# Attention scores of four heads in four 32-row groups of TensorE, with Q stored once

## The chip, the cores and the metric

The kernel runs on one Trainium2 chip, on all 8 cores; each core computes one of eight batch elements and the cores exchange nothing. The metric is the device time of the slowest core, in microseconds (us), as the median of several runs.

## The reference

Four transformer-like layers on x (8 x 128 tokens x 128 channels, float32). Layers 0 to 2 have 16 heads of 8 channels. Per layer: a normalisation with scale and shift from a condition vector, self attention, a second normalisation, cross attention over 77 context tokens, a third, and an MLP. Cut to the attention that the change touches:

```
q = (h @ w_q + b_q).reshape(B, L, 16, 8)
scores = einsum('bqhd,bkhd->bhqk', q, k) / sqrt(8)
scores = where(mask, scores, very negative)      # layers 0 and 2 only, in some of the attentions
attn = softmax(scores, axis=-1)                  # layer 1's cross attention: over its 16 largest scores
o = einsum('bhqk,bhkd->bqhd', attn, v).reshape(B, L, 128) @ w_o + b_o
x = x + gate * o
```

Layer 1's self attention works in two windows of 64 tokens, after a shift by 32. Layer 2's self attention rotates q and k by position (rope) and has a 128 x 128 mask. Layer 3 is an attention over the context with one head of 128 channels, followed by a router over three experts.

## The kernel before

The work is a list of eleven phases (`PHASES`, L31): SELF, CROSS, GELU for layer 0; WINDOW, TOP, GLU for layer 1; ROPE, CROSS, GELUT for layer 2; PROTO, EXPERTS for layer 3. Below they are phase 0 to phase 10. Each engine has its own program, written out in order, that walks over these phases; semaphores (`Event`, counted per phase) join them. There is no planner: the order of each engine's queue is the order of its Python block. Everything stays on chip; all loads are issued by SyncE (SP) ahead of time, L443 to L457, in the order: FIRST, two pieces of W0, two key masks (77 bytes each, one partition), the self mask, the rest of W0, ROWS_BC (rows that are broadcast to 128 partitions), the context CT, router_b (3 numbers broadcast to 128 partitions), W1, TABLES, W2, W3.

A phase with heads (0, 1, 3, 4, 6, 7) goes like this. VectorE (DVE) takes the statistics, GpSimd (POOL) the power for `rstd` (L474), DVE writes XN, TensorE (PE) transposes it (L859), DVE scales it to HT. PE projects q (and k, v in phases 0, 3, 6), L861 to L890. The channels lie on the partitions, so chunk c of four heads (`NCH` = 4 chunks, `CH` = 4 heads) lies on partitions 32c to 32c+31. The keys are laid out four times side by side by `mask_heads` (L1214), each copy with the channels of one head of every chunk kept and the others zero (`KM` for own keys, `KMC` for context keys), so that one matmul gives the scores of the four heads of a chunk in one PSUM bank.

Before, Q goes into `QZ` [128, 4 chunks, 128 queries], which is cleared once by a memset (L466). ScalarE (ACT) writes chunk c by its own instruction on its 32 partitions (`copy_q`, L574, the instruction at L585): four in phases 0, 1 and 3, three in phase 4 (whose chunk 0 takes another way, below). In phase 6 POOL writes them by four additions (`rope_sums`, L532). The score matmul of chunk c (`scores`, L917; L938, in the window phase L935) contracts over all 128 partitions: the other 96 rows of QZ[:, c] are zero. PE waits for chunk c's own count of `qz_ready`. Ahead of the scores, `add_masks` (L895) writes masks into the banks: in phases 1 and 7 a product of one row of ones with one row of key mask for each chunk (L911), in phase 6 a 128 x 128 product (L914).

In phase 7 all chunks, and in phase 4 chunk 0, go by a product of weights and keys that was prepared a phase earlier (`setup_qk` L832, its matmuls at L838 contract over 32 rows, chunk c on rows 32c to 32c+31 into bank c); their scores are HT against QKC (L922).

The softmax of a chunk follows when its scores are done: DVE takes the negated maxima (`maxima`, L1292); ACT takes the exponentials, for the first chunks (`BY_HEAD`: 0, 1, 2 in phases 0 and 6; 0, 1 in phases 1, 3, 7) head by head with the maximum as bias (L624), for the others after DVE has subtracted the maximum (L1298) in one instruction (L628). Then PE transposes (L956, L963), ACT or DVE copies to PT, PE multiplies with the values (L987, window: L979), copies, transposes (L993), sums, normalises (L1371), transposes (L997) and projects (L1003); DVE adds the result to X (L1390), the last instruction of the phase. In phase 4 (TOP) DVE finds the 16 largest of every row in place of the maximum (L1305, L1311, L1318, L1324), chunks 0 and 1 first, then 2 and 3.

Two more things matter. In phase 0 DVE reads the rows (`read_rows`, L1233) between copies that the attention needs, and waits there for ROWS_BC and router_b to land (L1231). And PE's program holds matmuls of zeros (`idle`, L738, counts in `IDLE`, L110) at places where PE would wait.

Of the kernel before, what the change touches and what calls it, by code (L numbers as in the profile page):

```python
# [13 lines left out]
P = 128  # L14
CORES = 8
# [161 lines left out]
def build(nc, first, x, ctx_t, tables, rows, router_row, key_mask0, key_mask2, self_mask, w_dram, out):  # L177
# [4 lines left out]
    with ctx:  # L182
# [16 lines left out]
        router_b = sb("router_b", [P, NE])  # L199
        key_mask_u = sb("key_mask_u", [1, 2, NC], u8)  # L200
        key_mask_b = sb("key_mask_b", [1, 2, NC], bf16)
        self_mask_u = sb("self_mask_u", [P, P], u8)
        self_mask_b = sb("self_mask_b", [P, P], bf16)
        ident_b = sb("ident_b", [P, P], bf16)
        ones_b = sb("ones_b", [1, P], bf16)
        ones_f = sb("ones_f", [1, P])
# [29 lines left out]

        QZ = sb("QZ", [P, NCH, P])
        KM = sb("KM", [P, CH, P])
# [109 lines left out]
        rope_sum = event("rope_sum", (ROPE,))  # L348
        qz_ready = event("qz_ready", HEADS, NCH)
        km_ready = event("km_ready", OWN_KV, 2)  # L350
# [90 lines left out]
        def _(sp):  # L441
# [3 lines left out]
            sp.dma_start(W[0][:, W0_QKV:W0_FIRST], w_dram[0][:, W0_QKV:W0_FIRST]).then_inc(loaded["w0_qkv"], 16)  # L445
            sp.dma_start(key_mask_u[:, 0, :], key_mask0).then_inc(loaded["masks"], 16)
            sp.dma_start(key_mask_u[:, 1, :], key_mask2).then_inc(loaded["masks"], 16)
            sp.dma_start(self_mask_u[:, :], self_mask).then_inc(loaded["masks"], 16)
# [14 lines left out]
        def _(pool):  # L463
            pool.memset(zero_b[:, :], 0.0).then_inc(zeros_ready, 1)  # L464
            pool.memset(minus_half[:, :], -0.5).then_inc(consts_ready, 1)
            pool.memset(QZ[:, :, :], 0.0).then_inc(consts_ready, 1)  # L466
            pool.memset(VW[:, :, :, :], 0.0).then_inc(consts_ready, 1)
# [64 lines left out]
            def rope_sums(p):  # L532

                pool.wait_ge(rope_mult.sem, rope_mult.count(p, 2))
                for c in range(NCH):
                    lo, hi = 32 * c, 32 * c + 32
                    pool.tensor_tensor(QZ[lo:hi, c, :], rope_q[lo:hi, 0, :], rope_q[lo:hi, 1, :],  # L537
                                       ALU.add).then_inc(qz_ready.sem, 1)

                pool.wait_ge(qz_ready.sem, qz_ready.count(p, NCH))  # L540

# [21 lines left out]
        def _(act):  # L563
# [10 lines left out]
            def copy_q(p):  # L574

                kind, l = PHASES[p], LAYER[p]
                act.wait_ge(q_proj.sem, q_proj.count(p))
                if p == 0:
                    act.wait_ge(consts_ready, 3)
# [154 lines left out]
        def _(pe):  # L734
# [156 lines left out]

            def score_parts(p, c):
                return [(0, CH // 2), (CH // 2, CH)] if c == 0 and PHASES[p] in (SELF, WINDOW) else [(0, CH)]

            def add_masks(p):  # L895

                kind, n = PHASES[p], nk(PHASES[p])
                if p in QK_AT:

                    pe.wait_ge(qk_ready, qk_products(p))  # L900
                if kind in (CROSS, ROPE):
                    pe.wait_ge(masks_ready, 4)
                if qk_chunks(p) and has_query_bias(p):
                    pe.wait_ge(qk_ready, qk_products(p))
                    pe.matmul(bank(0, 0, CH * n), ones_f[:, :], key_terms[:, :, :], start=True, stop=False)
# [11 lines left out]
            def scores(p, c):  # L917
                kind, n = PHASES[p], nk(PHASES[p])
                if c < qk_chunks(p):
                    pe.wait_ge(h_ready.sem, h_ready.count(p))  # L920
                    pe.wait_ge(qk_ready, qk_products(p))
                    pe.matmul(bank(c, 0, CH * n), HT[:, :], QKC[:, c, :, :], start=False,  # L922
                              stop=True).then_inc(s_done.sem, 1)
                    return
                pe.wait_ge(qz_ready.sem, qz_ready.count(p, c + 1))
                if c == 0 and kind in CTX:
                    wait_setup(pe, kv_read, p)

                halves = score_parts(p, c)
                for i, (h0, h1) in enumerate(halves):  # L930
                    if c == 0 and kind in OWN_KV:
                        pe.wait_ge(km_ready.sem, km_ready.count(p, 2 * (i + 1) // len(halves)))
                    if kind == WINDOW:
                        for at in (0, WIN):
                            ins = pe.matmul(PS[at:at + WIN, c, h0 * n:h1 * n], QZ[:, c, at:at + WIN],  # L935
                                            KM[:, h0:h1, at:at + n], start=True, stop=True, skip_group_check=True)
                    else:
                        ins = pe.matmul(bank(c, h0 * n, h1 * n), QZ[:, c, :], keys_of(p)[:, h0:h1, 0:n],  # L938
                                        start=kind not in (CROSS, ROPE), stop=True)
                ins.then_inc(s_done.sem, 1)  # L940

# [123 lines left out]
            for p, kind in enumerate(PHASES):  # L1065
# [12 lines left out]
                if kind in HEADS:  # L1078
# [3 lines left out]
                    idle(IDLE["keys"].get(kind, 0))  # L1082
                    for c in range(NCH):
                        scores(p, c)
                    if kind == TOP:
# [39 lines left out]
        def _(dve):  # L1125
# [4 lines left out]
            def value_pads():  # L1130

                for v in [V, *VC]:
                    dve.memset(v[:, :, HD + 1:], 0.0)
                    dve.memset(v[:, :, HD:HD + 1], 1.0)
                dve.wait_ge(consts_ready, 3)
                for t in range(2):
# [400 lines left out]
def pack(inputs):  # L1537
# [9 lines left out]
    def parts(m, *which):  # L1547
# [42 lines left out]
        x=np.ascontiguousarray(a("x")[b]), ctx=np.ascontiguousarray(a("ctx_1024")[b].T),  # L1590
        key_mask0=np.ascontiguousarray(a("mask_BxS2_bf0")[b:b + 1]),
        key_mask2=np.ascontiguousarray(a("mask_BxS2_bf1")[b:b + 1])) for b in range(CORES)]
    return shared, own
# [16 lines left out]
```

## Time and profile before

| what | us |
|---|---|
| median of 3 runs | 132.83 |
| lowest and highest run | 132.32, 134.9 |
| span of the profiled execution, its slowest core (core 1) | 132.1 |
| spans of its 8 cores | 125.1 to 132.1 |
| PE, DVE, ACT, POOL busy on core 1 | 111.6, 78.9, 61.7, 24.2 |

The profiled span of 132.1 runs from the first to the last instruction of core 1; the median of the runs lies 0.7 above it. Times in the rows count from the start of the span of the core named. PEclk is the granted TensorE clock: 1.00 is 2.4 GHz and 0.50 is 1.2 GHz. The same program takes 125.1 us on one core and 132.1 on another, so the slowest core's own history matters as much as the shares of busy time.

### The profile page before, as it was taken

The numbers are of one execution on the slowest core, as the hardware profiler recorded it, in microseconds if no ns is written. First come the engines' busy times: TensorE is split into PE (matmuls) and PEld (weight loads), VectorE is DVE, ScalarE is ACT, GpSimd is POOL, SyncE is SP. The second block draws the span as 40 slices with busy tenths as digits, with TensorE's granted clock in tenths as the row PEclk, the third lists the DMA queues.
The fourth block names the chain that finished last, engine by engine and source line by source line (L and its number), as shares of the span: only waits on it lengthen the run. The fifth ranks groups of instructions, "written<-read, shape, count | busy, mean of one in ns | idle before, by whom it ended". The sixth has DMA issues, their size and how long they took to land.

```text
span 132.1 us, 2189 instructions; the slowest of 8 cores (125.1 to 132.1 us)
## 1 busy us (share of the span) xinstructions
PE 111.6 (85%) x738; PEld 69.0 (52%) x738; DVE 78.9 (60%) x322; ACT 61.7 (47%) x184; POOL 24.2 (18%) x46
## 2 busy tenths in 40 slices
PE   7799709999988997899966989967998998897991
PEld 2366405656654473565213556653465654585970
DVE  6568334245836378546999546747874684464362
ACT  4569500045862849303609451820970095471740
POOL 5100017110002209020082004018500100201000
PEclk9999975556999999999999999999999999999998
DMA  4698399999000000000000000000000000000000
GB/s 90 127 250 293 90 344 304 350 348 385 37 0 0 5 0 0 0 0 5 0 2 0 0 0 0 5 0 0 0 0 0 7 0 2 2 0 0 5 0 20
DMA packets 2032, 8.83 MB, mean 67 GB/s; under 512 B 612, under 2 KB 1380, under 8 KB 1380
## 3 DMA queue, kind: packets, MB, share of 16 engines
q1 hardware_dynamic: 1876, 8.62, 20.6%
q8 instruction: 6, 0.10, 0.3%
q10 hardware_dynamic: 144, 0.07, 0.2%
q14 instruction: 6, 0.05, 0.1%
HBM read 8.61 MB, written 0.07 MB: 66 GB/s over the span
## 4 chain that ended last, share of the span: by engine, by line
PE 27%; issue 20%; DVE 10%; ACT 6%; POOL 5%; POOLq 1%; DVEq 0%; ACTq 0%
PE PS L1025 2%; PE PS L738 2%; DVE left_a L1311 2%; PE PS L1017 2%; PE PS L1009 2%; PE PS L1058 1%; DVE top8a L1305 1%; ACT E L638 1%; ACT E L624 1%; ACT PT L645 1%; PE PS L859 1%; DVE left_b L1324 1%; POOL rstd L474 1%; POOL QZ L537 1%; ACT QZ L585 1%
## 5 line engine op out<-in xcount | busy, mean ns | idle before, releaser
L738 PE MATMUL PS<-zero_b 128*128 128x512 bf16 x70 | 24.4, 435 | 2.4 <-POOL zero_b L464 0.9
L624 ACT ACTIVATE E<-PS,MX 128x128 f32<-128x128 f32 (+2 forms) x48 | 12.0, 366 | 10.4 <-DVE MX L1292 10.3
L474 POOL TENSOR_TENSOR rstd<-var_eps,minus_half 128x1 f32<-128x1 f32 x10 | 5.5, 551 | 60.7 <-DVE var_eps L1149 60.7
L1292 DVE TENSOR_REDUCE MX<-PS 128x4 f32<-128x512 f32 (+2 forms) x20 | 11.0, 551 | 6.5 <-PE PS L938 6.1
L738 PEld LDWEIGHTS PS<-zero_b 128*128 128x128 bf16 x70 | 7.7, 126 | 10.7 <-issue 3.7
L585 ACT ACTIVATE QZ<-PS,FIRST 32x128 f32<-32x128 f32 x15 | 5.4, 359 | 15.1 <-PE PS L869 10.7
L956 PE MATMUL PS<-FIRST,E 128*77 128x128 f32 (+1 forms) x66 | 10.3, 282 | 2.3 <-ACT E L624 1.5
L956 PEld LDWEIGHTS PS<-FIRST,E 128*77 128x77 f32 (+1 forms) x66 | 7.4, 144 | 7.0 <-ACT E L624 4.1
L572 ACT ACT_TABLE_LOAD x8 | 10.3, 1283 | 0.1
L993 PE MATMUL PS<-FIRST,OT 128*128 128x128 f32 x24 | 5.1, 319 | 3.9 <-DVE OT L1348 3.9
L938 PE MATMUL PS<-KM,QZ 128*128 128x512 f32 (+1 forms) x18 | 7.4, 555 | 1.2 <-DVE KM L1219 0.9
L1154 DVE TENSOR_SCALAR XN<-X,mean_var,rstd 128x128 f32<-128x128 f32 x10 | 3.8, 383 | 6.7 <-POOL rstd L474 6.7
L1390 DVE TENSOR_TENSOR X<-XP,PS 128x128 f32<-128x128 f32 x7 | 2.0, 287 | 9.3 <-PE PS L1003 6.2
L660 ACT ACTIVATE ONT<-PS 128x128 f32<-128x128 f32 (+2 forms) x7 | 1.7, 262 | 12.0 <-PE PS L997 12.0
L645 ACT ACTIVATE PT<-PS 77x512 f32<-77x512 f32 (+2 forms) x10 | 5.9, 594 | 1.6 <-PE PS L956 1.6
L993 PEld LDWEIGHTS PS<-FIRST,OT 128*128 128x128 f32 x24 | 2.9, 149 | 5.8 <-DVE OT L1348 4.1
L938 PE MATMUL PS<-KMC,QZ 128*128 128x308 f32 x14 | 5.8, 572 | 0.0
L859 PE MATMUL PS<-FIRST,XN 128*128 128x128 f32 x10 | 3.3, 332 | 2.6 <-DVE XN L1154 2.5
L938 PEld LDWEIGHTS PS<-KM,QZ 128*128 128x128 f32 x18 | 3.3, 189 | 4.3 <-issue 2.2
L1344 DVE COPY PT<-PS 128x512 f32<-128x512 f32 (+2 forms) x8 | 4.9, 618 | 1.0 <-PE PS L956 0.9
L638 ACT ACTIVATE E<-PS,MX 128x77 f32<-128x77 f32 x16 | 3.9, 326 | 2.8 <-DVE left_a L1311 2.7
L1172 DVE TENSOR_SCALAR HT<-PS,PRM 128x128 f32<-128x128 f32 (+2 forms) x9 | 3.5, 394 | 2.9 <-PE PS L859 2.9
(231 smaller groups left out, 234.4 us busy)
## 6 DMA issues: line engine op xcount, KB each, us to landing
W<-in_w SPq DMA_DIRECT2D x1, 2052.5 KB, 27.6
W<-in_w SPq DMA_DIRECT2D x1, 1920.0 KB, 18.8
W<-in_w SPq DMA_DIRECT2D x1, 1600.0 KB, 21.9
W<-in_w SPq DMA_DIRECT2D x1, 1088.0 KB, 8.3
ROWS_BC<-in_rows SPq DMA_DIRECT2D x1, 1088.0 KB, 12.2
W<-in_w SPq DMA_DIRECT2D x1, 192.0 KB, 4.2
W<-in_w SPq DMA_DIRECT2D x1, 128.0 KB, 3.3
TABLES<-in_tables SPq DMA_DIRECT2D x1, 128.0 KB, 18.3
```

The lines of the kernel that those rows point to most:

```text
L474: pool.tensor_tensor(rstd[:, :], var_eps[:, :], minus_half[:, :], ALU.pow).then_inc(rstd_done.sem, 1)
L572: act.activation(table_probe[:, 3 + p:4 + p], table_probe[:, 0:1], func)
L585: ins = act.activation(QZ[lo:hi, c, :], PS[lo:hi, BQ, 0:P], ACT.Identity, bias=vcol(l, "q" if kind in CTX else "qkv", 0, 1, lo, hi))
L624: ins = act.activation(dst[:, j, :], bank(c, j * n, j * n + n), ACT.Exp, bias=MX[:, c, j:j + 1])
L638: ins = act.activation(E1[:, c, j, :], bank(c, j * NC, j * NC + NC), ACT.Exp, bias=MX[:, c, j:j + 1])
L645: act.activation(dst, src, ACT.Copy).then_inc(pt_ready[c].sem, 1)
L738: pe.matmul(bank(at, 0, 512), zero_b[:, :].broadcast_to([P, P]), zero_b[:, :].broadcast_to([P, 512]), start=True, stop=True)
L938: ins = pe.matmul(bank(c, h0 * n, h1 * n), QZ[:, c, :], keys_of(p)[:, h0:h1, 0:n], start=kind not in (CROSS, ROPE), stop=True)
L956: ins = pe.transpose(bank(BT[c], j * P, j * P + P, n), E[:, c, j, 0:n], ident)
L993: pe.transpose(bank(c, P, 2 * P), OT[:, c, :], ident).then_inc(ot_done.sem, 1)
L1292: dve.tensor_reduce(MX[:, c, :], bank(c, 0, CH * n).rearrange("p (h k) -> p h k", h=CH), AX.X, ALU.max, negate=True).then_inc(max_done.sem, 1)
L1344: dve.tensor_copy(dst, src).then_inc(pt_ready[c].sem, 1)
```

## The change

Q is stored once, as QT [128, 128], by one instruction (ACT in phases 0, 1, 3, 4; POOL in phase 6). The scores of chunk c contract over the 32 partitions of its own heads, which puts the four chunks into four row groups of the array. In phases 0 and 3 the order is half by half over all chunks (heads 0 and 1 of every chunk, then 2 and 3), where only chunk 0 was split before. The row of ones and the key masks now lie on all 128 partitions, so that the mask product of chunk c uses row 32c; both key masks are loaded with a broadcast to 128 partitions. The memset of QZ goes.

```diff
-        key_mask_u = sb("key_mask_u", [1, 2, NC], u8)
-        key_mask_b = sb("key_mask_b", [1, 2, NC], bf16)
+        key_mask_u = sb("key_mask_u", [P, 2, NC], u8)
+        key_mask_b = sb("key_mask_b", [P, 2, NC], bf16)
-        ones_b = sb("ones_b", [1, P], bf16)
+        ones_b = sb("ones_b", [P, P], bf16)
-        QZ = sb("QZ", [P, NCH, P])
+        QT = sb("QT", [P, P])
...
-            sp.dma_start(key_mask_u[:, 0, :], key_mask0).then_inc(loaded["masks"], 16)
-            sp.dma_start(key_mask_u[:, 1, :], key_mask2).then_inc(loaded["masks"], 16)
+            sp.dma_start(key_mask_u[:, 0, :], key_mask0.partition_broadcast(P)).then_inc(loaded["masks"], 16)
+            sp.dma_start(key_mask_u[:, 1, :], key_mask2.partition_broadcast(P)).then_inc(loaded["masks"], 16)
...
-            pool.memset(QZ[:, :, :], 0.0).then_inc(consts_ready, 1)
...
-                for c in range(NCH):
-                    lo, hi = 32 * c, 32 * c + 32
-                    pool.tensor_tensor(QZ[lo:hi, c, :], rope_q[lo:hi, 0, :], rope_q[lo:hi, 1, :],
-                                       ALU.add).then_inc(qz_ready.sem, 1)
-
-                pool.wait_ge(qz_ready.sem, qz_ready.count(p, NCH))
+                pool.tensor_tensor(QT[:, :], rope_q[:, 0, :], rope_q[:, 1, :], ALU.add).then_inc(q_ready.sem, 1)
...
-                for c in range(qk_chunks(p), NCH):
-                    lo, hi = 32 * c, 32 * c + 32
-                    if l == 2:
-                        ins = act.activation(QZ[lo:hi, c, :], PS[lo:hi, BQ, 0:P], ACT.Copy)
-                    else:
-                        ins = act.activation(QZ[lo:hi, c, :], PS[lo:hi, BQ, 0:P], ACT.Identity,
-                                             bias=vcol(l, "q" if kind in CTX else "qkv", 0, 1, lo, hi))
-                    ins.then_inc(qz_ready.sem, c + 1 if c == qk_chunks(p) else 1)
+                act.activation(QT[:, :], bank(BQ, 0, P), ACT.Identity,
+                               bias=vcol(l, "q" if kind in CTX else "qkv")).then_inc(q_ready.sem, 1)
...
-                        m = key_mask_b[0:1, 0 if LAYER[p] == 0 else 1, :]
-                        pe.matmul(bank(c, 0, CH * n), ones_b[:, :], m.unsqueeze(1).broadcast_to([1, CH, n]),
+                        at = 0 if c < qk_chunks(p) else 32 * c
+                        m = key_mask_b[at:at + 1, 0 if LAYER[p] == 0 else 1, :]
+                        pe.matmul(bank(c, 0, CH * n), ones_b[at:at + 1, :], m.unsqueeze(1).broadcast_to([1, CH, n]),
...
+            def scores_of_heads(p, c, h0, h1):
+
+                kind, n, lo = PHASES[p], nk(PHASES[p]), 32 * c
+                if kind == WINDOW:
+                    for at in (0, WIN):
+                        ins = pe.matmul(PS[at:at + WIN, c, h0 * n:h1 * n], QT[lo:lo + 32, at:at + WIN],
+                                        KM[lo:lo + 32, h0:h1, at:at + n], start=True, stop=True, skip_group_check=True)
+                    return ins
+                return pe.matmul(bank(c, h0 * n, h1 * n), QT[lo:lo + 32, :], keys_of(p)[lo:lo + 32, h0:h1, 0:n],
+                                 start=kind not in (CROSS, ROPE), stop=True)
+
+            def scores(p):
+                kind, first = PHASES[p], qk_chunks(p)
+                if first:
+                    pe.wait_ge(h_ready.sem, h_ready.count(p))
+                    pe.wait_ge(qk_ready, qk_products(p))
+                    for c in range(first):
+                        scores_of_keys(p, c)
+                    if first == NCH:
+                        return
+                pe.wait_ge(q_ready.sem, q_ready.count(p))
+                if kind in CTX:
+                    wait_setup(pe, kv_read, p)
+                halves = [(0, CH // 2), (CH // 2, CH)] if kind in (SELF, WINDOW) else [(0, CH)]
+                for i, (h0, h1) in enumerate(halves):
+                    if kind in OWN_KV:
+                        pe.wait_ge(km_ready.sem, km_ready.count(p, 2 * (i + 1) // len(halves)))
+                    for c in range(first, NCH):
+                        ins = scores_of_heads(p, c, h0, h1)
+                        if h1 == CH:
+                            ins.then_inc(s_done.sem, 1)
```

`scores_of_keys` is the old matmul of HT against QKC. The event `qz_ready` (four counts a phase) becomes `q_ready` (one), and the waits for `consts_ready` count one less.

## Rows read from the trace of the kernel before

**Rows 1.** Cores: span and mean granted clock of two of the eight

```profile
core 0: 125.1 us, clock 1.000
core 1: 132.1 us, clock 0.944
```

**Rows 2.** Waits of core 1: who waited for whom, total, times, longest

```profile
DVE GATES L1233 <- DMA router_b<-in_router_row: 4.3, 1, 4.3
```

**Rows 3.** Windows of core 1: length, busy of PE, PEld, DVE, ACT, POOL, PEclk, DMA

```profile
15.00:18.40 3.40, 0.63 (x11) 0.24 (x5) 0.00 (x0) 0.56 (x2) 0.00 (x0) 0.99 0.59 218
18.40:32.00 13.60, 12.31 (x37) 7.29 (x38) 5.72 (x21) 3.01 (x11) 3.79 (x6) 0.50 1.00 346
```

**Rows 4.** Timeline, DVE's last instruction of phases 0 and 1, on core 0

```profile
19.32 0.29 DVE L1390 TENSOR_TENSOR X<-XP,PS 128x128 f32<-128x128 f32 x1 [1.41 <-PE PS L1003]
31.91 0.29 DVE L1390 TENSOR_TENSOR X<-XP,PS 128x128 f32<-128x128 f32 x1 [1.41 <-PE PS L1003]
```

**Rows 5.** The same two instructions on core 1

```profile
22.79 0.29 DVE L1390 TENSOR_TENSOR X<-XP,PS 128x128 f32<-128x128 f32 x1 [1.86 <-PE PS L1003]
38.82 0.29 DVE L1390 TENSOR_TENSOR X<-XP,PS 128x128 f32<-128x128 f32 x1 [1.41 <-PE PS L1003]
```

**Rows 6.** Timeline of core 1 late in phase 6: four 32-row products in four groups

```profile
84.59 0.80 PE L838 MATMUL PS<-KMC,W 32*128 32x308 f32 x8
```

**Rows 7.** Timeline of core 1, phase 7: four 128-row products of the same width

```profile
104.13 2.34 PE L922 MATMUL PS<-QKC,HT 128*128 128x308 f32 x8
```

**Rows 8.** Timeline of core 1, phase 0: exponentials of three chunks

```profile
9.51 3.21 ACT L624 ACTIVATE E<-PS,MX 128x128 f32<-128x128 f32 x12 [0.49 <-DVE MX L1292]
```

**Rows 9.** Timeline of core 1, phase 1

```profile
27.57 1.20 PE L911 MATMUL PS<-key_mask_b,ones_b 1*128 1x308 bf16 x4
27.68 1.51 ACT L585 ACTIVATE QZ<-PS,FIRST 32x128 f32<-32x128 f32 x4 [5.91 <-PE PS L869]
...
28.71 3.96 PE L938 MATMUL PS<-KMC,QZ 128*128 128x308 f32 x8
...
30.65 2.00 ACT L624 ACTIVATE E<-PS,MX 128x77 f32<-128x77 f32 x8 [1.46 <-DVE MX L1292]
...
34.11 0.46 ACT L628 ACTIVATE E<-D 128x308 f32<-128x308 f32 x1
```

**Rows 10.** Timeline of core 0, phase 1

```profile
23.17 2.34 PE L938 MATMUL PS<-KMC,QZ 128*128 128x308 f32 x8
```

**Rows 11.** Timeline of core 1, phase 3

```profile
47.91 1.52 ACT L585 ACTIVATE QZ<-PS,FIRST 32x128 f32<-32x128 f32 x4 [2.19 <-PE PS L876]
...
49.22 1.29 DVE L1292 TENSOR_REDUCE MX<-PS 128x4 f32<-128x256 f32 x3
...
49.45 0.56 ACT L607 ACTIVATE VW<-PS 64x128 f32<-64x128 f32 x2
...
50.03 1.75 ACT L624 ACTIVATE E<-PS,MX 128x64 f32<-128x64 f32 x8
```

**Rows 12.** Timeline of core 1, phase 4: DVE's first search, chunks 0 and 1

```profile
61.37 1.46 DVE L1305 MAX8 top8a<-PS 128x8 f32<-128x77 f32 x8 [0.79 <-PE PS L922]
```

**Rows 13.** Timeline of core 1, phase 6

```profile
89.39 2.16 POOL L537 TENSOR_TENSOR QZ<-rope_q 32x128 f32<-32x128 f32 x4 [2.97 <-DVE rope_q L1282]
89.55 1.17 DVE L1219 TENSOR_TENSOR KM<-k_roped,FIRST 128x256 f32<-128x256 f32 x2
...
90.86 3.67 PE L938 MATMUL PS<-KM,QZ 128*128 128x512 f32 x8 [0.93 <-DVE KM L1219]
```

**Rows 14.** Timeline of core 1: SP's issue of two loads (start, time of the issue)

```profile
4.24 0.43 SPq L452 DMA_DIRECT2D CT<-in_ctx  x1
4.71 1.35 SPq L453 DMA_DIRECT2D router_b<-in_router_row  x1
```

**Rows 15.** The page's DMA issues: size, us from issue to landing

```profile
CT<-in_ctx SPq DMA_DIRECT2D x1, 38.5 KB, 12.0
...
router_b<-in_router_row SPq DMA_DIRECT2D x1, 1.5 KB, 13.9
```

More of the change, by code:

```diff
@@ L348, in build @@
         rope_sum = event("rope_sum", (ROPE,))
-        qz_ready = event("qz_ready", HEADS, NCH)
+        q_ready = event("q_ready", HEADS)
         km_ready = event("km_ready", OWN_KV, 2)
@@ L577, in copy_q @@
                 act.wait_ge(q_proj.sem, q_proj.count(p))
-                if p == 0:
-                    act.wait_ge(consts_ready, 3)
-                for c in range(qk_chunks(p), NCH):
-                    lo, hi = 32 * c, 32 * c + 32
-                    if l == 2:
-                        ins = act.activation(QZ[lo:hi, c, :], PS[lo:hi, BQ, 0:P], ACT.Copy)
-                    else:
-                        ins = act.activation(QZ[lo:hi, c, :], PS[lo:hi, BQ, 0:P], ACT.Identity,
-                                             bias=vcol(l, "q" if kind in CTX else "qkv", 0, 1, lo, hi))
-                    ins.then_inc(qz_ready.sem, c + 1 if c == qk_chunks(p) else 1)
+                act.activation(QT[:, :], bank(BQ, 0, P), ACT.Identity,
+                               bias=vcol(l, "q" if kind in CTX else "qkv")).then_inc(q_ready.sem, 1)
             def copy_qk(p):
@@ L890, in project @@
                 ins.then_inc(v_proj.sem, 1)
-            def score_parts(p, c):
-                return [(0, CH // 2), (CH // 2, CH)] if c == 0 and PHASES[p] in (SELF, WINDOW) else [(0, CH)]
             def add_masks(p):
@@ L915, in add_masks, with scores_of_keys @@
                                   self_mask_b[:, :].unsqueeze(1).broadcast_to([P, CH, P]), start=True, stop=False)
-            def scores(p, c):
-                kind, n = PHASES[p], nk(PHASES[p])
-                if c < qk_chunks(p):
+            def scores_of_keys(p, c):
+                n = nk(PHASES[p])
+                pe.matmul(bank(c, 0, CH * n), HT[:, :], QKC[:, c, :, :], start=False, stop=True).then_inc(s_done.sem, 1)
+            def scores_of_heads(p, c, h0, h1):
[7 more added lines that the diff above has]
+                                 start=kind not in (CROSS, ROPE), stop=True)
@@ L920, in scores @@
+            def scores(p):
+                kind, first = PHASES[p], qk_chunks(p)
+                if first:
                     pe.wait_ge(h_ready.sem, h_ready.count(p))
                     pe.wait_ge(qk_ready, qk_products(p))
[L922 to L926, printed above, removed]
+                    for c in range(first):
[4 more added lines that the diff above has]
+                if kind in CTX:
@@ L927, in scores @@
                     wait_setup(pe, kv_read, p)
-                halves = score_parts(p, c)
+                halves = [(0, CH // 2), (CH // 2, CH)] if kind in (SELF, WINDOW) else [(0, CH)]
                 for i, (h0, h1) in enumerate(halves):
-                    if c == 0 and kind in OWN_KV:
+                    if kind in OWN_KV:
                         pe.wait_ge(km_ready.sem, km_ready.count(p, 2 * (i + 1) // len(halves)))
[L933 to L939, printed above, removed]
@@ L940, in scores @@
-                ins.then_inc(s_done.sem, 1)
+                    for c in range(first, NCH):
+                        ins = scores_of_heads(p, c, h0, h1)
+                        if h1 == CH:
+                            ins.then_inc(s_done.sem, 1)
             def transposes(p, c):
@@ L1082, in _ @@
                     idle(IDLE["keys"].get(kind, 0))
-                    for c in range(NCH):
-                        scores(p, c)
+                    scores(p)
                     if kind == TOP:
@@ L1134, in value_pads @@
                     dve.memset(v[:, :, HD:HD + 1], 1.0)
-                dve.wait_ge(consts_ready, 3)
+                dve.wait_ge(consts_ready, 2)
                 for t in range(2):
@@ L1590, in pack @@
         x=np.ascontiguousarray(a("x")[b]), ctx=np.ascontiguousarray(a("ctx_1024")[b].T),
-        key_mask0=np.ascontiguousarray(a("mask_BxS2_bf0")[b:b + 1]),
-        key_mask2=np.ascontiguousarray(a("mask_BxS2_bf1")[b:b + 1])) for b in range(CORES)]
+        key_mask0=np.ascontiguousarray(a("mask_BxS2_bf0")[b]),
+        key_mask2=np.ascontiguousarray(a("mask_BxS2_bf1")[b])) for b in range(CORES)]
     return shared, own
```

## The prediction

> **What bounds the kernel now.** First the cores: the same program takes 125.1 us on core 0 and 132.1 on core 1 [rows 1], and the time of a run is that of the slowest. So the first question is what core 1 has that core 0 has not. The waits of core 1 answer half of it: DVE stands 4.3 us for the landing of router_b, in phase 0, where it reads the rows between the attention's copies [rows 2]. The windows answer the other half: in the 3.4 us up to 18.40 PE is busy for 0.63, and then the granted clock is 0.50, 1.2 GHz, for 13.6 us, up to 32.0, though PE is busy for 12.31 of them [rows 3]. What that costs is read from phase 1, from the end of one addition to X to the end of the next: 32.20 - 19.61 = 12.59 us on core 0 [rows 4], 39.11 - 23.08 = 16.03 on core 1 [rows 5]. The excess is 3.44 us over the 8.9 us of the phase that ran at the lower level (23.08 to 32.0): 0.39 us lost for each microsecond at 1.2 GHz. A late DMA and a clock that fell after PE stood idle make nearly all of the 7 us between the cores. Within the phases the bound changes from engine to engine; I go to each place where scores are made and ask who is late there.
>
> **What four row groups are worth to PE.** The trace of before has the case: four products of 32 rows each, 308 columns wide, in four row groups and four banks, all eight matmul instructions (an fp32 product is two) within 0.80 us [rows 6]. Four such products over 128 rows, one after the other, take 2.34 [rows 7]. So the scores of a phase shrink to 0.80/2.34 = 0.34 of their time, but a single chunk isn't done sooner: all four come together, about when the first came before. PE gets time back; the first maximum does not start earlier for it.
>
> **Phase 0: 0.** ACT makes the exponentials of three chunks in 3.21 us without a break, 1.07 a chunk, from 9.51 on [rows 8]. PE makes a chunk of this width in 3.67/4 = 0.92 (phase 6, same shapes) [rows 13]. ACT is the slower, so scores that come all at once wait for ACT. The three ACT instructions saved (1.1 us) lay in the time in which ACT would wait for the first maximum. On core 1 the phase ends with the 4.3 us wait for router_b anyway [rows 2], which hides any change of up to 4.3 us. Bounds 0 and 0.
>
> **Phase 1: -1.0 on core 1, -0.1 at full clock.** On core 1 this phase ran at 1.2 GHz. The masks take PE from 27.57 to 28.77, the scores 28.71 to 32.67, the first exponential starts at 30.65, 1.94 after the first score matmul, and the last L628 starts at 34.11 [rows 9]. After the change the masks shrink by 0.34 to some 0.4 us, to 28.0; QT is ready after one of the four ACT instructions, 27.68 + 0.38 = 28.06. The scores start at 28.1, the first exponential at 28.1 + 1.94 = 30.0. Then ACT isn't held up by late chunks any more: its own work up to the last L628 is 2.00 + 0.46 for the other L628 and about 0.57 for the copy between them, 3.03, so this starts at 33.1 and not at 34.11: 1.0 us. At full clock the four chunks take 2.34 on core 0 [rows 10], 0.58 each, against 1.0 for ACT (2.00/2), so ACT was the bound there and only the shorter masks count: 0.1. Bounds 0 and -1.3.
>
> **Phase 3: -0.3.** ACT's row is a chain without a gap: four instructions for Q from 47.91, two for VW from 49.45, exponentials from 50.03 [rows 11]. With one for Q (0.38) and VW (0.56) ACT is free at 48.9, and the first maximum decides: DVE starts it at 49.22 and needs 1.29/3 = 0.43, so 49.65, plus the step between engines 49.7. 50.03 - 49.7 = 0.3. DVE starts it right behind its own work, so scores that come up to a few tenths later (now half by half) don't show at once. Bounds 0 and -0.35.
>
> **Phase 4: 0.** DVE's search over chunks 0 and 1 runs for 1.46 us in one piece from 61.37, released by the product of keys (L922), not by Q [rows 12]. Chunk 1 comes when it came before; chunks 2 and 3 are searched much later. The step from 128-row to 32-row products may cost 0.1. Bounds 0 and +0.1.
>
> **Phase 6: -0.2.** PE starts when KM is written, 90.72, not when Q is: POOL's first addition takes 2.16/4 = 0.54 from 89.39 and is done at 89.93 [rows 13]. So three additions less are worth nothing by themselves. But DVE's two KM instructions lie beside them and take 1.17 together; the nearest DVE row of this width without such company is 0.43 [rows 11], which would be 0.86. Bounds 0 and -0.3; I take -0.2, since the one addition that is left covers part of it. From there ACT leads as in phase 0.
>
> **Loads: +0.3.** Two loads of one row become 128 rows of 77 bytes each, ahead of the rest of W0, ROWS_BC and router_b, and router_b's landing is what core 1 waits for [rows 2]. The nearest row is router_b itself, 128 rows of 12 bytes: issued at 4.71, landed 13.9 later, 18.6; CT was issued at 4.24 and landed at 16.2 [rows 14, 15]. Small rows took 2.4 us more there, with W1's packets already coming in. Bounds 0 (they slip in between) and 2 x 2.4 = 4.8; I take 0.3, near the lower end, because little else is in the queues when the masks are issued. If the masks land late, DVE stops at the conversion, with phase 0's KM behind it; the spare 4.3 us take that. The memset of QZ lies at the start, ahead of any data.
>
> **What the saved PE time does.** After the scores PE waits for the first exponentials with nothing to do: the program has no zeros there. It loses 2.4 us of work in each of phases 0 and 6 (0.66 x 3.67) [rows 13], 1.5 in phase 1 at full clock (0.66 x 2.34) [rows 10] and 2.6 at half (0.66 x 3.96) [rows 9], and I estimate 1 each in phases 3 and 4 from the same ratio. What stands against the change is that the clock fell on core 1 after a stretch in which PE was nearly idle, and took 13.6 us to rise, until just then, at 32.0, when the long series of phase 1's scores had nearly run through [rows 3, 9]. That series is now a third as long. By the row's price, 3.5 us more at 1.2 GHz cost 1.4 us where PE's small products are on the path (the tails of phases 1 and 3: transposes, values, projection), and a third of it, 0.4, in phase 6, where ACT leads. The length of 3.5 is my estimate: about the time of the series of scores that is gone, 3.67 in phase 6 [rows 13]. In phase 0 it costs nothing on core 1.
>
> The Trainium skill, TensorE: Matmul & The Clock Gate, "What's actually happening", says that the throttled rate is the default and that activity releases it; the fall behind the wait for router_b agrees [rows 3]. By this rule the shorter scores cost clock; by the page's table of packing alone the change would be pure gain. The page TensorEngine Tiling (Array Packing), "PSUM Bottleneck", says that tiling speeds up TensorE but not what empties PSUM; by it phases 0, 3 and 6 gain nothing from faster products, which is also what the rows gave [rows 8, 13].
>
> **Sum.** Against the profiled span of 132.1: -1.0 - 0.3 - 0.2 + 0.3 = -1.2 with the clock as it was. The median of the runs is 132.83, 0.7 above the span, and I add the differences to it. My forecast is that on the slowest core one such stretch at 1.2 GHz comes on the path (phase 1's lower clock lasts longer, or it falls in phase 3) and one in phase 6: + 1.4 + 0.4. So -1.2 + 1.8 = +0.6, 133.4 us. A difference of 2% (2.66 us) is about what a measurement of this kernel can tell from no change, so this is no change.
>
> **Rivals.** (A) The clock stays as it was: concurrent products still count as work, or the gaps fall well. Then -1.2: 131.6. For it: PE keeps its zeros and 111.6 us of busy time, and phase 7 is untouched. Against: the fall behind a PE that did little [rows 3]. (B) The clock falls on the slowest core in phase 1, phase 3 and phase 4 or twice in one of them, and in phase 6: three times 1.4 and 0.4, -1.2 + 4.6 = +3.4, 136.2, slower. It decides from the point where more than two further stretches of 3.5 us are on the path of one core (two give 134.8). For it: four of six attention phases lose a third to two thirds of a stretch's PE work, and the slowest of eight cores is counted, so one unlucky core is enough. (C) The mask loads delay router_b by 2.4 us, with the clock as in the forecast: 133.4 + 2.1 = 135.5. (D) Clear gain: the bound on core 1 was its half clock, and if the loads happen to land earlier or PE to pick up sooner, up to 3.4 us go with the gains of 1.2: 128.2. The row groups might also not run beside each other with the heads' shapes; then the scores take their old time, ACT's savings stay, and the time is that of A at 132.3.
>
> **Numbers.** Forecast 0.42; A, with the variant without concurrency, 0.25; B 0.17; C 0.08; D 0.08. The range reaches from below A to B: 131.0 to 136.3. Faster by over 2% (below 130.2): 0.09. Slower (above 135.5): B, half of C, 0.20. Within 2%: 0.71.
>
> **What would show it.** In the changed profile phase 6's eight score matmuls should be one row of about 1.2 us in place of 3.67, its exponentials of 3.21 should start 0.2 earlier relative to the phase's start, phase 3's about 0.3 earlier, phase 0's not at all. The row of DVE waiting for router_b should be there, 4 to 5 us. New stretches with PEclk 0.50 should lie behind the scores of phases 1, 3 and 6, on most cores and in phase 0 too. If PEclk is 0.90 and more all through and the time is 133 or above, my sum is wrong in the loads; if there are more stretches at 0.50 and the time falls, the price of 0.39 is wrong.

## The result, and the profile after

The changed kernel takes 136.1 and 137.4 us against 131.6 to 132.8 for the kernel before beside it: ratio 1.033, 95% interval 1.026 to 1.041, slower. These times and all ratios below are of undisturbed executions, other times below are medians of all; in the three disturbed ones here, of which the profile is one, one to three cores ran much longer at the lower clock, and the median of all five is 141.7. The forecast was 133.4, the range ended at 136.3. The profile is read on core 0, whose 132.8 us is what most cores take in every execution (130.9 to 135.4).

Cores of the profile after (span, granted clock):

```profile
core 0: 132.8 us, clock 0.905
core 1: 132.2 us, clock 0.904
...
core 4: 139.6 us, clock 0.866
```

Before, core 0 took 125.1 us at a clock of 1.000 [rows 1], and the eight cores lay between 125.1 and 132.1, four of them with a longer phase 1 or 4 (13.5 to 16.0 and 23.4 us). Now no core of the profile is below 132. So the loss is something that each core has.

Timeline of core 0 after (start, duration, engine, line, operation, idle time ahead and its releaser). L914 is the scores, L610 the exponentials, L1385 the addition to X that ends a phase:

```profile
8.56 0.20 DVE L1256 TENSOR_SCALAR key_mask_b<-key_mask_u 128x77 bf16<-128x77 uint8 x1 [2.54 <-DMA self_mask_u<-in_self_mask]
...
12.49 3.20 ACT L610 ACTIVATE E<-PS,MX 128x128 f32<-128x128 f32 x12 [4.82 <-DVE MX L1287]
...
22.77 0.29 DVE L1385 TENSOR_TENSOR X<-XP,PS 128x128 f32<-128x128 f32 x1 [1.41 <-PE PS L999]
...
26.52 0.80 PE L914 MATMUL PS<-KMC,QT 32*128 32x308 f32 x8 [0.21 <-ACT QT L572]
...
36.48 0.29 DVE L1385 TENSOR_TENSOR X<-XP,PS 128x128 f32<-128x128 f32 x1 [1.41 <-PE PS L999]
...
41.71 0.29 DVE L1385 TENSOR_TENSOR X<-XP,PS 128x128 f32<-128x128 f32 x1 [1.28 <-PE PS L1013]
...
45.57 0.37 ACT L572 ACTIVATE QT<-PS,FIRST 128x128 f32<-128x128 f32 x1 [2.19 <-PE PS L862]
...
47.33 1.75 ACT L610 ACTIVATE E<-PS,MX 128x64 f32<-128x64 f32 x8 [0.80 <-DVE MX L1287]
...
55.52 0.29 DVE L1385 TENSOR_TENSOR X<-XP,PS 128x128 f32<-128x128 f32 x1 [1.47 <-PE PS L999]
...
83.40 0.29 DVE L1385 TENSOR_TENSOR X<-XP,PS 128x128 f32<-128x128 f32 x1 [0.65 <-PE PS L1013]
...
89.24 1.14 PE L914 MATMUL PS<-KM,QT 32*128 32x512 f32 x8 [0.67 <-DVE KM L1214]
...
91.10 3.20 ACT L610 ACTIVATE E<-PS,MX 128x128 f32<-128x128 f32 x12 [3.08 <-DVE MX L1287]
...
97.03 1.51 PE L983 MATMUL PS<-PT,V 128*32 128x128 f32 x24
...
98.47 1.12 PE L989 MATMUL PS<-FIRST,OT 128*128 128x128 f32 x4
...
101.59 0.29 DVE L1385 TENSOR_TENSOR X<-X,PS 128x128 f32<-128x128 f32 x1 [1.56 <-PE PS L999]
```

The products do what the change says: phase 1's scores take 0.80 us where they took 2.34 [rows 10], phase 6's 1.14 where they took 3.67 [rows 13], and QT is one instruction of 0.37 where QZ was four in 1.52 [rows 11]. Phase 3's exponentials start 5.33 us after the phase does (47.33 - 42.00); before it was 5.68. And yet the phases are longer. A fall, below, is a place where the granted clock goes from 1.00 to 0.50. From one addition's end to the next, phase 1 takes 36.77 - 23.06 = 13.71 us, where core 0 took 12.59 [rows 4]; phase 3 13.81, phase 6 101.88 - 83.69 = 18.19, where every core of before took 12.8 and 16.4. The windows of core 0 show where this comes from, in pairs of stretches in phases 0, 1, 3 and 6 (length, busy time of PE, PEld, DVE, ACT, POOL, PEclk, DMA share, GB/s):

```profile
5.20:8.60 3.40, 1.45 (x8) 0.90 (x8) 0.71 (x4) 0.53 (x2) 0.00 (x0) 1.00 0.71 200
8.60:18.80 10.20, 7.20 (x42) 5.21 (x43) 6.00 (x14) 4.21 (x14) 0.00 (x0) 0.50 0.98 312
25.60:29.00 3.40, 1.63 (x15) 0.81 (x16) 2.60 (x9) 1.52 (x7) 0.46 (x1) 1.00 1.01 338
29.00:32.40 3.40, 3.40 (x21) 2.46 (x22) 1.67 (x5) 2.44 (x8) 0.00 (x0) 0.51 0.81 278
46.10:49.50 3.40, 1.50 (x37) 0.92 (x38) 3.04 (x9) 2.58 (x13) 2.54 (x5) 1.00 0.00 0
49.50:52.90 3.40, 3.40 (x38) 2.51 (x38) 1.84 (x6) 1.24 (x6) 0.93 (x1) 0.51 0.00 0
90.00:93.90 3.90, 1.62 (x12) 0.84 (x8) 3.18 (x5) 2.80 (x12) 2.14 (x4) 1.00 0.00 0
93.90:100.70 6.80, 5.92 (x47) 3.69 (x47) 3.15 (x9) 2.82 (x9) 0.00 (x0) 0.50 0.00 0
```

In phases 1, 3 and 6 the pairs tell one story: while ACT and DVE work on scores that came all at once, PE is busy for less than half of the stretch; then the granted clock is 0.50, 1.2 GHz, just where PE has its long row of transposes and values. In phase 0 the fall comes earlier, at 8.60, ahead of the scores and behind a stretch in which DVE waited for the masks. Cores 1, 2 and 6 fall at the same places; on cores 3, 4, 5 and 7 some last longer (on core 4 that of phase 3 from about 51 to 71 us), and no run says why.

Before, the same places looked like this. Core 1, the windows from 4.45 us into phase 3 and from 5.84 us into phase 6 (those of core 0 above lie 4.10 and 6.31 us into them), with the same columns:

```profile
48.80:52.20 3.40, 2.47 (x25) 1.39 (x21) 2.88 (x8) 3.31 (x15) 2.90 (x5) 1.00 0.00 0
90.90:94.30 3.40, 3.40 (x8) 1.51 (x9) 2.25 (x4) 1.58 (x7) 3.09 (x6) 1.00 0.00 0
```

PE was busy for 2.47 and 3.40 of the 3.40 us, where it now is for 1.50 of 3.40 and 1.62 of 3.90, and the clock stayed at 1.00.

### The profile page after: what moved, and what is told of

Read it like the earlier page. It is cut to its first block, busy times and chain, and to the rows that moved or that the text cites. A ratio compares the mean times of both kernels' runs of the same rounds, so it can differ in the third digit from the quotient of the medians.

```text
span 139.6 us, 2206 instructions; the slowest of 8 cores (132.2 to 139.6 us)
## 1 busy us (share of the span) xinstructions
PE 116.5 (83%) x756; PEld 71.8 (51%) x756; DVE 78.4 (56%) x322; ACT 58.0 (42%) x173; POOL 22.2 (16%) x42
## 4 chain that ended last, share of the span: by engine, by line
PE 39%; issue 23%; DVE 11%; ACT 5%; POOL 4%; POOLq 0%; DVEq 0%; ACTq 0%
PE PS L724 5%; PE PS L952 3%; PE PS L983 2%; PE PS L1021 2%; PE PS L742 2%; ACT E L610 2%; DVE left_a L1306 2%; PE PS L1013 2%; PE PS L1005 2%; PE PS L914 2%; PE PS L989 2%; PE PS L975 2%; PE PS L999 1%; PE PS L1054 1%; DVE top8a L1300 1%
## 5 line engine op out<-in xcount | busy, mean ns | idle before, releaser
L724 PE MATMUL PS<-zero_b 128*128 128x512 bf16 x70 | 27.1, 486 | 2.2 <-POOL zero_b L464 0.9
L952 PE MATMUL PS<-FIRST,E 128*77 128x128 f32 (+1 forms) x66 | 13.5, 351 | 8.8 <-ACT E L610 8.2
L610 ACT ACTIVATE E<-PS,MX 128x128 f32<-128x128 f32 (+2 forms) x48 | 11.8, 369 | 12.9 <-DVE MX L1287 12.9
L952 PEld LDWEIGHTS PS<-FIRST,E 128*77 128x77 f32 (+1 forms) x66 | 9.6, 181 | 14.0 <-ACT E L610 12.3
L724 PEld LDWEIGHTS PS<-zero_b 128*128 128x128 bf16 x70 | 8.1, 133 | 12.5 <-issue 4.4
L1287 DVE TENSOR_REDUCE MX<-PS 128x4 f32<-128x512 f32 (+2 forms) x20 | 10.1, 547 | 3.9 <-PE PS L914 3.5
L572 ACT ACTIVATE QT<-PS,FIRST 128x128 f32<-128x128 f32 x4 | 1.5, 368 | 17.7 <-PE PS L855 12.6
L1385 DVE TENSOR_TENSOR X<-XP,PS 128x128 f32<-128x128 f32 x7 | 2.0, 288 | 9.7 <-PE PS L999 6.6
L636 ACT ACTIVATE PT<-PS 77x256 f32<-77x256 f32 (+2 forms) x12 | 4.0, 362 | 5.5 <-PE PS L959 5.2
L983 PE MATMUL PS<-PT,VC 77*32 77x128 f32 x96 | 5.4, 329 | 0.6 <-ACT PT L631 0.6
L1343 DVE COPY OT<-PS 128x128 f32<-128x128 f32 x12 | 3.4, 287 | 3.8 <-PE PS L983 2.8
L654 ACT ACTIVATE G<-PS,FIRST 128x128 f32<-128x128 f32 x8 | 2.3, 369 | 6.9 <-PE PS L1005 6.9
## 6 DMA issues: line engine op xcount, KB each, us to landing
TABLES<-in_tables SPq DMA_DIRECT2D x1, 128.0 KB, 18.7
```

The costliest lines, as they stand in the source:

```text
L610: ins = act.activation(dst[:, j, :], bank(c, j * n, j * n + n), ACT.Exp, bias=MX[:, c, j:j + 1])
L636: act.activation(dst, src, ACT.Copy).then_inc(pt_last_ready[half].sem, 1)
L724: pe.matmul(bank(at, 0, 512), zero_b[:, :].broadcast_to([P, P]), zero_b[:, :].broadcast_to([P, 512]), start=True, stop=True)
L952: ins = pe.transpose(bank(BT[c], j * P, j * P + P, n), E[:, c, j, 0:n], ident)
L983: ins = pe.matmul(PS[32 * j:32 * j + 32, c, 0:P], vals[0:n, CH * c + j, :], PT[0:n, c, j, :], start=True, stop=True, skip_group_check=True)
L1287: dve.tensor_reduce(MX[:, c, :], bank(c, 0, CH * n).rearrange("p (h k) -> p h k", h=CH), AX.X, ALU.max, negate=True).then_inc(max_done.sem, 1)
```

## The experiments

The theory: the shorter scores leave PE idle behind them, the clock falls there on each core, and the small products of the phase's tail pay. Rival 1: the wider mask loads are the loss. Rival 2: it is the 32-row shape, not the idle time. Each ratio is against the kernel before on the same chip.

**Rival 1, the masks.** Either the loads alone in the kernel before, or the changed kernel with its loads made late (the same three lines moved behind router_b, and the conversion to the end of phase 0).

```diff
-        key_mask_u = sb("key_mask_u", [1, 2, NC], u8)
+        key_mask_u = sb("key_mask_u", [P, 2, NC], u8)
...
-            sp.dma_start(key_mask_u[:, 0, :], key_mask0).then_inc(loaded["masks"], 16)
+            sp.dma_start(key_mask_u[:, 0, :], key_mask0.partition_broadcast(P)).then_inc(loaded["masks"], 16)
```

> The kernel before, with only the two key masks loaded and converted on 128 partitions (row 0 alone is used). Theory M (the loads of the masks cost): DVE waits 2 us and more for the self mask ahead of the conversion in phase 0 (it waited 2.54 us on core 0 in the changed kernel, not at all before), phase 0 ends later on the cores that did not wait for router_b, and the median rises by 1 to 2 us. Theory C (the clock is all that costs): the same DVE wait, but the median within 0.5 us of before, since PE's score matmuls are the old long ones and phase 0 ends behind router_b anyway.

133.2 us, ratio 1.004 (0.998 to 1.009). DVE waits 1.9 to 2.7 us for the masks on four cores, and the time hardly moves. On two of these four (PE busy for 1.5 and 1.6 us between 5.2 and 8.6) the clock falls in phase 0 as on core 0 of the changed kernel, with the scores as they were: that fall comes with the masks.

```diff
-                if p == 0:
-                    convert_masks()
                 if kind in (SELF, WINDOW):
...
                     glu(p)
+                if p == 0:
+                    convert_masks()
```

> The changed kernel with the three mask loads behind router_b and the conversion at the end of phase 0. Theory M: the whole loss goes but for what the clock takes; 133 us or less. Theory C: phase 0's exponentials start at 9.5 again, but the stretches at 1.2 GHz behind the scores of phases 1, 3 and 6 stay, 24 us of them on a typical core; 135 to 137 us.

137.1 us, ratio 1.029 (1.021 to 1.038). The wait is gone, phase 0 ends at 21.0 in the mean of the cores (22.3 with the change, 21.2 before), and the median core over all executions gains 1.4 us (132.9 to 131.5). But on most cores phase 1 still takes 13.7, phase 3 13.8, phase 6 18.2, and the slowest core gains nothing that can be told from noise. The masks are not the loss.

**The theory, from the other side.** Zeros, products of a zero tile into a bank that nobody reads at that time, fill PE's gap: the first number of them behind the scores, the second between the transposes of chunks 0 and 1.

```diff
+FILL = {SELF: (8, 3), CROSS: (6, 2), WINDOW: (6, 2), TOP: (4, 0), ROPE: (8, 3)}
...
                     scores(p)
+                    fill = FILL.get(kind, (0, 0)) if not (kind == CROSS and LAYER[p] == 2) else (0, 0)
+                    idle(fill[0], BQ)
...
                         transposes(p, 0)
+                        idle(fill[1], BK)
```

> The changed kernel with matmuls of zeros behind the scores (8 in phases 0 and 6, 6 in phases 1 and 3, 4 in phase 4) and 2 or 3 behind the first transposes, so that PE works about as long as before. Theory C: the falls of the clock behind the scores of phases 1, 3 and 6 go, mean clock 0.96 and more, and the time is 131 to 133 us; what is left over 131.6 is the wait for the masks. Theory M: the clock may recover but the time stays at 135 or more. A third theory, that 32-row matmuls cost time of their own, would leave phases 3 and 6 longer than before at full clock (12.8 and 16.4 us).

132.7 us, ratio 0.999 (0.986 to 1.012). Phase 3 takes 12.4 us on all cores, phase 6 16.1 on seven; one core still falls in each of phases 1, 4 and 6. Both edits together:

> Both: late masks and zeros behind the scores. If both theories hold and add, this is the fastest of the four, 130 to 131.6 us, below the kernel before; the sum of gains that was forecast for an unchanged clock (-1.2 us) must show here, phase 3 and phase 6 shorter than before by 0.3 and 0.2 us. If it is no faster than before, the row groups give nothing even with the clock kept.

131.0 us, ratio 0.984 (0.972 to 0.996). PE does more work, and the kernel takes 6 us less than the same one without zeros (137.1). Timeline of core 4 of this kernel (L725 are zeros, L1389 the addition to X), then its windows in phase 6:

```profile
38.73 0.29 DVE L1389 TENSOR_TENSOR X<-XP,PS 128x128 f32<-128x128 f32 x1 [1.28 <-PE PS L1014]
...
51.14 0.29 DVE L1389 TENSOR_TENSOR X<-XP,PS 128x128 f32<-128x128 f32 x1 [1.47 <-PE PS L1000]
...
79.02 0.29 DVE L1389 TENSOR_TENSOR X<-XP,PS 128x128 f32<-128x128 f32 x1 [0.65 <-PE PS L1014]
...
86.71 3.21 ACT L611 ACTIVATE E<-PS,MX 128x128 f32<-128x128 f32 x12 [3.08 <-DVE MX L1291]
86.82 1.04 PE L725 MATMUL PS<-zero_b 128*128 128x512 bf16 x4
...
91.57 1.01 PE L984 MATMUL PS<-PT,V 128*32 128x128 f32 x24
...
95.13 0.29 DVE L1389 TENSOR_TENSOR X<-X,PS 128x128 f32<-128x128 f32 x1 [1.41 <-PE PS L1000]
```

```profile
85.60:89.00 3.40, 3.34 (x19) 1.45 (x16) 2.98 (x5) 2.29 (x10) 2.17 (x4) 1.00 0.00 0
89.00:95.80 6.80, 5.96 (x60) 3.73 (x60) 3.84 (x13) 3.42 (x11) 0.00 (x0) 1.00 0.01 2
```

Phase 3 takes 12.41 us and phase 6 16.11 (95.42 - 79.31), and on the other seven cores the same; two cores fall in phase 7 (12.8 and 13.1 us). The 24 values products take 1.01 us, not 1.51. From the start of the exponentials to the end of the phase it is 8.71 us here and 10.78 on core 0 after: 2.07 for 6.8 us at 1.2 GHz.

**Does each place have a gap of its own?** The same kernel with the entry ROPE (phase 6), then with the entry WINDOW (phase 3) taken out of FILL.

> The kernel with late masks and zeros, without the zeros of phase 6. If each phase's fall comes from its own gap: phases 1, 3, 4 as with all zeros (12.5, 12.4, 21.3 us), phase 6 back to about 18.2 us from 16.1, on nearly every core. If a fall depends on what several phases have done together, phase 6 stays at 16.1 on most cores.

Core 0, two windows of phase 6 and the additions at its ends:

```profile
85.80:89.20 3.40, 1.31 (x8) 0.84 (x8) 2.92 (x6) 2.98 (x12) 1.46 (x2) 0.99 0.00 0
89.20:96.00 6.80, 6.45 (x47) 3.68 (x47) 3.09 (x9) 2.83 (x8) 0.00 (x0) 0.50 0.01 2
```

```profile
78.52 0.29 DVE L1389 TENSOR_TENSOR X<-XP,PS 128x128 f32<-128x128 f32 x1 [0.65 <-PE PS L1014]
...
96.71 0.29 DVE L1389 TENSOR_TENSOR X<-X,PS 128x128 f32<-128x128 f32 x1 [1.55 <-PE PS L1000]
```

Phase 6 is back at 18.19 us, and at 17.3 to 18.2 on all eight cores; phases 1, 3 and 4 stay at 12.5, 12.4 and 21.3. (The one execution took 130.2 us, which by itself says nothing.)

> The same without the zeros of phase 3 alone. Own gap: phase 3 at 13.8 us and not 12.4, the stretch at 1.2 GHz in it and up to the start of phase 4, all others as with all zeros. Together: 12.4.

Phase 3 takes 13.5 to 13.8 us on five cores and 12.4 on three. Phase 4, which keeps its zeros, takes 23.4 on three cores, one of them without a fall in phase 3, and one core falls in phase 1; so a fall is mostly, and not always, a matter of the phase's own gap. In the same stretch of the phase, from 3.8 us after its start, core 0 and then core 1 show:

```profile
42.80:46.20 3.40, 1.57 (x40) 0.83 (x37) 3.32 (x10) 2.55 (x12) 2.25 (x5) 1.00 0.00 0
46.20:49.60 3.40, 3.40 (x36) 2.57 (x38) 1.84 (x6) 1.25 (x6) 1.22 (x1) 0.50 0.00 0
...
40.10:43.50 3.40, 1.57 (x40) 0.85 (x37) 3.31 (x10) 2.55 (x13) 2.27 (x5) 1.00 0.00 0
43.50:46.90 3.40, 3.21 (x43) 2.15 (x43) 2.25 (x9) 1.69 (x7) 1.21 (x1) 1.00 0.00 0
```

The two cores did the same work at the same points of the phase, and one fell and the other did not. A gap makes the fall possible; what decides on which core it comes, these runs don't show. (The one execution took 131.7 us.)

**Rival 2, the shape.** The kernel before keeps its 128-row products, but in phase 6 those of chunks 1 to 3 are cut to one column, so their scores are left out.

```diff
                     else:
+                        if kind == ROPE and c > 0:
+                            ins = pe.matmul(bank(c, 0, 1), QZ[:, c, :], KM[:, 0, 0:1], start=False, stop=True)
+                            continue
```

> The kernel before (128-row products, four copies of Q, no row groups), phase 6 alone changed: the scores of chunks 1 to 3 are one column in place of 512, so these scores are left out and PE is idle for 2.6 us in their place. If missing PE work is the cause, whatever shape the work has: a fall behind the scores and phase 6 about 18 us instead of 16.36. If the 32-row products themselves are what lets the clock fall (they count for less), the clock holds and phase 6 is 16.3 us.

Core 1, windows and timeline of phase 6 (L939 are the cut products, L1393 the addition to X):

```profile
84.10:87.50 3.40, 1.98 (x12) 1.25 (x10) 2.56 (x5) 1.87 (x8) 2.86 (x5) 1.00 0.00 0
87.50:94.30 6.80, 6.44 (x49) 4.19 (x49) 3.49 (x9) 3.67 (x12) 0.00 (x0) 0.50 0.00 0
```

```profile
77.68 0.29 DVE L1393 TENSOR_TENSOR X<-XP,PS 128x128 f32<-128x128 f32 x1 [0.65 <-PE PS L1020]
...
84.70 0.72 PE L939 MATMUL PS<-KM,QZ 128*128 128x1 f32 x6
...
95.98 0.29 DVE L1393 TENSOR_TENSOR X<-X,PS 128x128 f32<-128x128 f32 x1 [1.41 <-PE PS L1006]
```

Phase 6 takes 18.30 us here and 17.0 to 18.5 on all eight cores, without row groups in its scores; the whole kernel takes 134.1 us against 132.9. (The four 32-row products of [rows 6] run in this kernel too, as in the kernel before, but at the end of phase 5, at 77.50 here and 84.59 there, and so not late in phase 6; they lie 6.6 us ahead of the windows.) Rival 2 falls: the fall needs no 32-row scores, only the gap. What 32-row products count for beside 128-row ones isn't measured.

**How much filling?** Half of the zeros:

```diff
-FILL = {SELF: (8, 3), CROSS: (6, 2), WINDOW: (6, 2), TOP: (4, 0), ROPE: (8, 3)}
+FILL = {SELF: (4, 1), CROSS: (3, 1), WINDOW: (3, 1), TOP: (2, 0), ROPE: (4, 1)}
```

> Late masks and half of the zeros (4 and 1, 3 and 1, 3 and 1, 2, 4 and 1). Half the missing work given back. If what counts is that PE does something in each gap, this is as good as all zeros, 131 us. If the amount counts, falls come back in some phases or cores and the median is between 131.0 and 137.1, some 133.

131.9 us, ratio 1.000 (0.989 to 1.012), an interval that overlaps that of all zeros. Phases 3 and 6 hold (12.4 and 16.1 on all cores), but three cores fall in phase 4 (23.4 to 24.5) and two in phase 1. Phases 1 and 4 show falls with all zeros too (the repeat below, on two cores and one), so how many zeros are enough there stays open.

**What is the kernel with both edits worth?** Three kernels on one chip: the control with nothing but late masks in the kernel before; the best one again; and the best one with IDLE's norm of phase 7 raised from 1 to 3, since two of its cores had shown a fall there.

> Control: the kernel before, and of the change nothing; alone its mask loads are moved behind router_b and their conversion to the end of phase 0. It says how much of the late-masks kernel's 131.0 us comes from the loads and not from the row groups. If the row groups (with zeros behind them) are worth their 0.76 us of phases 1, 3, 4 and 6, this kernel is at 131.8 to 132.5 against 132.9 for the kernel before: ratio 0.992 to 1.000. Rival: all of the gain is the loads, then it is at 131.0 and ratio 0.984, and the row groups add nothing. Rival 2: the kernel before never waited for its masks on the slowest core, ratio 1.000 within 0.003.

Inconclusive: 130.8 to 137.9 us over six executions, median 135.5, too wide a spread for a ratio. It lends no support to the rival that late loads alone make the gain, and doesn't exclude it; what they are worth without the row groups stays open.

> The kernel with late masks and zeros once more, unchanged, on the same chip as the two others of this call, so that the control and the variant of phase 7 stand against it and not against a run on another chip. Expected 130.5 to 131.5, ratio 0.980 to 0.990. If it is over 0.995 here the first measurement was a lucky one, and the row groups with zeros are worth less than the 0.76 us of their phases.

131.05 us in the median of 12 executions against 132.62 of 23 for the kernel before, ratio 0.993 (0.982 to 1.004). The first measurement was a little lucky: expected was 0.980 to 0.990. The phases are where they were, but single cores still fall: two at 18.2 and 20.6, behind the wait for router_b, with 16.5 and 15.6 us for phase 1, one each in phases 4 and 6, two in phase 7. The two measurements of the kernel with row groups, zeros and late masks, 0.984 and 0.993, suggest about 1% over the one before; the second interval alone includes no gain at all, and how the gain divides between row groups and late loads is open.

> The kernel with late masks and zeros, with the zeros between the norm and the head of phase 7 raised from 1 to 3. Two cores of the one run before showed falls of the granted clock at 96.6 and 98.6 us, with phase 7 at 12.8 and 13.1 us instead of 11.75. If missing PE work in front of phase 7 causes them, phase 7 is 11.7 to 11.9 on all cores and the time 130.0 to 131.0, a ratio of 0.978 to 0.986. Rival: these falls come from the wait for other cores' data and not from that place; then they stay on one or two cores and the time is that of the unchanged one, 131.0, or 0.2 longer from the added zeros.

130.9 us, ratio 0.999 (0.989 to 1.008), not told apart from its neighbour, and short of the 0.978 to 0.986 that was expected. Phase 7 takes 11.9 to 12.0 us on all cores, where in the unchanged one six take 11.75 and two 13.05: the falls are gone and each core pays 0.1 to 0.2 for it. That fits the gap theory, on one execution of each. Three cores now fall at 81.0, 2 us into phase 6 and ahead of its scores (17.4 to 17.5 us), as one does in the unchanged kernel, and no time is won.

## Why the prediction was wrong

**The terms of the phases at full clock were right.** With the clock held, phase 1 takes 12.50 against 12.60 us before (forecast -0.1 at full clock), phase 3 12.42 against 12.78 (-0.3), phase 4 21.32 against 21.38 (0), phase 6 16.11 against 16.36 (-0.2): -0.8 in all. The -1.0 for phase 1 at half clock, the largest term of the sum, was not tried by itself, so no run shows it. Scores 3.2 times as fast give phase 6 nothing: its 0.25 us are won before them. KM's two instructions take 0.92 us and not 1.17, with one addition of POOL beside them and not four, and from the first score to the first exponential it is 1.86 us both before (92.72 - 90.86 [rows 13]) and after (91.10 - 89.24). KM's instructions on core 0 after, and the exponentials on core 1 before:

```profile
88.18 0.92 DVE L1214 TENSOR_TENSOR KM<-k_roped,FIRST 128x256 f32<-128x256 f32 x2
...
92.72 3.21 ACT L624 ACTIVATE E<-PS,MX 128x128 f32<-128x128 f32 x12 [3.33 <-DVE MX L1292]
```

The Trainium skill, TensorEngine Tiling (Array Packing), "PSUM Bottleneck", says that tiling doesn't speed up what empties PSUM; the rows agree, the exponentials that read it take 3.20 us, before 3.21.

**The step that failed is the count of the falls**: "on the slowest core one such stretch at 1.2 GHz comes on the path (phase 1's lower clock lasts longer, or it falls in phase 3) and one in phase 6: + 1.4 + 0.4". The price of a stretch in phase 3 was right, 13.81 - 12.42 = 1.4. But the falls come on every core and in phases 1, 3 and 6 together: + 1.2 (13.71 - 12.50) + 1.4, and in phase 6 not 0.4 but 18.19 - 16.11 = 2.1. The 0.4 took phase 6 to be ACT's throughout. ACT leads for the 3.2 us of the exponentials; the fall comes 2.8 us into them and lasts 6.8, over values, sums and projection, where PE is on the path.

So -0.8 + 1.2 + 1.4 + 2.1 = +3.9 against a core that had no fall before, and in the mean of the cores +1.1 in phase 0 (22.3 - 21.2). The median core over all executions agrees in size: 127.0 to 128.5 us before (three chips), 132.9 after. Against the slowest core of before it is less, since that one had paid for a fall in phase 1 already (16.03 us, core 0 after 13.71) and for router_b: core 0 after is only 0.7 longer (132.8 - 132.1). The time of the slowest core rises because, with all cores at 132 and more, one that falls once more or longer (core 2 in phase 4, 23.4 us, span 133.7; core 7 in phase 1, 15.4 us, span 134.5) is the slowest.

The prediction's own list (2.4 us less work in phases 0 and 6, 1.5 in phase 1) named each place, and its list of signs expected the stretches "behind the scores of phases 1, 3 and 6, on most cores and in phase 0 too"; the sum then charged one and a third of them: it took a fall for an accident of single cores, as it was before (four of eight), and not for what the new gap does on each.

Rival B, three falls and one in phase 6, 136.2, had the mechanism and nearly the time, at a chance of 0.17; that its number is so near is in part luck, as it too has 0.4 for phase 6 and counts one fall more elsewhere. Rival A, the clock as it was, is near what the kernel with zeros is (132.7 us where it said 131.6); C fell, since router_b landed at 15.7 to 18.6 us on the cores, where it was 14.7 to 18.7 before, in the mean 0.6 later and not 2.4; nothing spoke for D.

The Trainium skill, TensorE: Matmul & The Clock Gate, "What's actually happening", says that the throttled rate is the default and that activity releases it. The trace agrees in both directions: zeros that compute nothing hold phase 6 at 16.11 us with the clock at 1.00, and scores left out without row groups bring 18.30 with 6.8 us at 0.50.

**The loads** were put at +0.3 and half right. The masks delayed not router_b but the conversion: DVE waits 2.5 us for self_mask on core 0, and no longer for router_b, whose row of 4 to 5 us was expected and is absent there (on the other cores it is 1.2 us at most). Making them late is worth nothing clear in the slowest core while the clock falls (ratio 1.033 to 1.029), and 1.6 us in the median once it doesn't (132.7 to 131.0); the two intervals overlap there too, but phase 0 ends 1.3 us earlier in the mean of the cores (21.8 to 20.5). "The spare 4.3 us take that" held for the two latest cores, which end phase 0 at 23.1 and 23.2 before (the latest after at 23.1), and not for the others, at 19.6 to 21.9 before and 21.8 to 22.7 after.

**Phase 0 at 0** missed because of the loads and the clock: core 0's exponentials start at 12.49 and not, as on this core before, at 10.91, and 10.2 us run at 1.2 GHz.

## What to carry to other kernels

Where PE leads nowhere, its busy time still kept the clock of this kernel: before shortening a long series of products, look at what stands behind it in the program, and when PE would then wait, put zeros there or expect each following row of small products to pay. Count such falls per core and per place, since a gap that the kernel makes is made on all cores, even if not each of them falls. And price a fall where it lies after the gap, not by who leads while PE waits.

## What was not expected of the hardware

- Four 32-row products in four row groups are 2.9 times as fast as four of 128 rows at 308 columns (0.80 against 2.34 us) and 3.2 times at 512 (1.14 against 3.67), fp32.
- Equal work gives unequal clocks: of eight cores with the same gap in phase 3, five fell and three did not, with PE busy for 1.57 us of the same stretch of the phase on four that fell and two that did not, and for 1.32 on one of each. What decides between them stays open.
- In phase 6 the granted clock stays at 0.50 for 6.8 us although PE is busy for 5.9 of them.
- With the two mask loads as 128 rows of 77 bytes ahead of it, the load of self_mask lands later: the conversion that waits for it begins at 6.9 to 8.6 us on the cores, and at 5.9 to 6.7 before.
- KM's two DVE instructions take 1.17 us with four additions of POOL beside them and 0.92 with one; that the additions are what slows them is likely and was not tried.
